# Values copied by ScalarE alone, both masks ahead of both halves of the scores, and the engines' lists that go with it

## Chip, cores, metric

The kernel runs on all 8 cores of one Trainium2 chip. Each core works on its own 640 tokens and exchanges nothing with the others. The time is device time of the slowest core in microseconds (us).

## What is computed

A block of windowed attention and feed-forward layers stands behind one layer of causal attention; both are closed by a layer norm. Cut to what matters here:

```python
x = layernorm(x + causal_attention(x))                  # "first attention", once
y = x
for i in range(6):                                      # 6 layers
    q, k, v = split(shift_tokens(y) @ Wqkv[i])          # 16 heads of 64
    q, k = rotary(l2norm(q) * qs[i]), rotary(l2norm(k) * ks[i])
    y = windowed_softmax_attention(q, k, v, window=32) @ Wo[i] + y
    h = layernorm(shift_tokens(y)) * g[i] + b[i]
    a, gate = split(h @ W1[i] + b1[i])                  # 341 wide each
    y = (a * gelu(gate)) @ W2[i] + b2[i] + y
x = layernorm(x + y)
```

## The kernel before

A core's 640 tokens are 5 tiles of 128, so 6 layers make 30 tiles, counted T = 0 to 29. The feed-forward part takes a layer's tiles in three chunks of 2, 2 and 1 tiles. No planner runs: each engine has a list, written by hand, of what it does in one step, and runs that list over and over for step s; an entry such as `at_tile(s - 18, scores, 0)` means "the first half of the scores of tile s - 18". All that counts is the order that comes out on each engine, since offsets of one list share a constant. In this text a step is named by the tile whose keys TensorE projects in it: step 0 to 4 of a layer. The chunks fall into steps 4, 1 and 3. Engines wait for each other by semaphores inside the pieces; an engine takes its pieces strictly in the order of its list.

Pieces that matter here:

- TensorE: `project_k`, `project_q` and `values` make k, q and v with weights split into a high and a low part (three products each). `turn_k`, `turn_q`, `turn_p`, `turn_o` transpose into two PSUM banks used in turn (`take_ring`, L292). `scores` (L653) writes a mask (L661, one product of 512 columns in bf16) into bank 4 or 5 and adds 32 small products (L665). `lower` (L676) takes off the maximum, `weigh` (L686) multiplies by the values, `outputs` (L695) by Wo. `mean`, `variance`, `spread`, `up` and `down` belong to a chunk; the first three and the scores share bank 4.
- ScalarE: copies out of PSUM (`copy_q`, `copy_k`, `copy_p`, `copy_o`, each in two halves), `square_k`, `square_q`, `exps`, `gates` (gelu), `fetch` (high part of the input, L836), and `round_weights` (L332), which rounds a piece of raw weights to its high part.
- VectorE: rotations (L1051, L1055), sums of squares (`sum_k`, `sum_q`), `floor_k`, `floor_q`, `top` (maximum of the scores, L1106), `total` (L1117) and `inverse` of the softmax, `share` (L1128), `scale_k` (L1101), and for a chunk `shift`, `centre` (writes `xc`, L1146), `add_eps` (writes `var`, L1151), `diagonal`, `normed`, `low_part`, `hidden`, `add_y`. `next_rot` (L345) scales a layer's rotary table.
- GpSimd: `add_k`, `add_q`, the norms by a power (`norm_k` L472, `norm_q` L477), `scale_q` (L490), `squares`, `deviation` (L501), and `split_weights` (the low part, L339).
- SyncE: in each step 16 transfers that move a tile's values into place (`move_v`, L407), then the load of the next piece of raw weights (L302). In step 1 that is Q of the next layer, in step 2 W1, in step 3 V, in step 4 K of the layer after. Two raw buffers are used in turn (K and W1, Q and V).

The values were copied out of PSUM by two engines: half 0 by ScalarE (L892), half 1 by VectorE (L1112). `move_v` waits for both halves.

Of the kernel before, what the change touches and what calls it, by code (L numbers as in the profile page):

```python
# [56 lines left out]
def build(nc, t):  # L57
    ctx = ExitStack()
    with ctx:
# [135 lines left out]
        STEPS = range(-3, ALL + 123)  # L195
# [182 lines left out]
        with nc.Block() as block:  # L378
# [50 lines left out]
            def _(pool):  # L429
# [78 lines left out]

                for s in STEPS:
                    at_tile(s - 81, add_k)  # L510
                    at_weights(s - 82, split_weights, W1_PIECE)
                    if s == -3:
                        rest_of_first()
                    at_tile(s - 81, add_q)
                    at_tile(s - 81, norm_k)
                    at_chunk(s - 80, squares)
                    at_chunk(s - 80, deviation)
                    at_tile(s - 81, norm_q)
                    at_tile(s - 81, scale_q)
                    at_weights(s - 80, split_weights, V_PIECE)  # L520
                    at_chunk(s - 94, last_deviation)
                    at_weights(s - 81, split_weights, K_PIECE)
                    at_weights(s - 81, split_weights, Q_PIECE)

            @block.tensor
            def _(pe):
# [125 lines left out]

                def scores(T, j):  # L653

                    o = T % SLOTS * P
                    take(pe, 4 + j, (exp_done, 2 * T + j + 1))
# [3 lines left out]
                    mask = maskw[:, 0:512] if T % TILES == 0 else maskw[:, 512:1024]  # L660
                    nc.tensor.matmul(ps[:, 4 + j, :], identb[:, :], mask, start=True, stop=True)  # L661
# [92 lines left out]

                for s in STEPS:
                    at_tile(s - 18, scores, 0)
                    at_tile(s - 19, turn_o, 0)
                    at_tile(s - 19, turn_o, 1)
                    at_tile(s - 18, scores, 1)
                    at_chunk(s - 17, up, 2)  # L760
                    at_tile(s - 18, lower, 0)
                    at_tile(s - 19, outputs)
                    at_chunk(s - 17, down)
                    at_tile(s - 17, values, 0)
                    at_tile(s - 17, values, 1)
                    at_chunk(s - 16, mean)
                    at_tile(s - 18, lower, 1)
                    at_tile(s - 16, project_k)
                    at_chunk(s - 16, variance)
                    at_tile(s - 18, turn_p, 0)  # L770
                    at_tile(s - 18, turn_p, 1)
                    at_chunk(s - 19, last_turn)
                    at_tile(s - 16, project_q, 0)
                    at_tile(s - 17, turn_k, 0)
                    at_tile(s - 17, turn_k, 1)
                    at_chunk(s - 16, spread)
                    at_tile(s - 16, project_q, 1)
                    at_tile(s - 18, weigh)
                    at_tile(s - 17, turn_q, 0)
                    at_tile(s - 17, turn_q, 1)  # L780
                    if s == -3:
                        rest_of_first()
                    at_chunk(s - 16, up, 0)
                    at_chunk(s - 16, up, 1)

            @block.scalar
            def _(act):
# [144 lines left out]
                for s in STEPS:  # L932
                    at_tile(s - 24, next_wo)
                    at_tile(s - 21, fetch_one_of, 4)
                    at_chunk(s - 22, next_ff)
                    at_tile(s - 21, fetch_one_of, 3)
                    at_tile(s - 21, fetch_one_of, 2)
                    at_tile(s - 22, copy_v, 0)
                    at_weights(s - 22, round_weights, W1_PIECE)
                    at_weights(s - 21, round_weights, V_PIECE)  # L940
                    at_tile(s - 23, exps, 1)
                    at_weights(s - 20, round_weights, K_PIECE)
                    if s == -3:
                        rest_of_first()
                    at_tile(s - 23, copy_p, 0)
                    at_tile(s - 23, copy_p, 1)
                    at_tile(s - 21, square_k)
                    at_tile(s - 22, copy_k, 0)
                    at_chunk(s - 21, gain)
                    at_tile(s - 22, copy_k, 1)  # L950
                    at_tile(s - 21, square_q)
                    at_tile(s - 22, copy_q, 0)
                    at_tile(s - 20, fetch_one_of, 1)
                    at_tile(s - 22, copy_q, 1)
                    at_chunk(s - 21, gates, 0)
# [4 lines left out]
                    at_chunk(s - 21, gates, 2)  # L960
                    at_tile(s - 22, exps, 0)
                    at_tile(s - 21, carry_k)
                    at_tile(s - 20, fetch_one_of, 0)

            @block.vector
            def _(dve):
# [245 lines left out]
                for s in STEPS:  # L1212
                    at_chunk(s - 57, add_y)
                    at_tile(s - 56, fetch_one_of, 2)
                    at_tile(s - 57, floor_q)
                    at_chunk(s - 56, shift)
                    at_tile(s - 56, fetch_one_of, 3)
                    at_tile(s - 56, fetch_one_of, 1)
                    at_tile(s - 56, fetch_one_of, 4)
                    at_tile(s - 56, fetch_one_of, 0)  # L1220
# [7 lines left out]
                    at_tile(s - 53, next_rot)  # L1228
                    at_tile(s - 58, inverse)
                    at_chunk(s - 56, normed)  # L1230
                    at_tile(s - 56, rotate_k0)
                    at_tile(s - 56, rotate_k1)
                    at_chunk(s - 56, low_part)
                    at_tile(s - 58, share)
                    at_tile(s - 56, rotate_q0)
                    at_tile(s - 56, rotate_q1)
                    at_tile(s - 57, top, 0)
                    at_tile(s - 56, sum_k)
                    at_tile(s - 57, top, 1)
# [101 lines left out]
```

## Time and profile before

| | |
|---|---|
| median of 3 runs | 628.17 us (628.15 to 628.49) |
| the profiled execution | 628.61 us |
| its span, first to last instruction, slowest core | 626.8 us |
| spans of the 8 cores | 623.7 to 626.8 us |
| busy: TensorE, VectorE, GpSimd, ScalarE | 567.3, 505.2, 467.0, 413.0 us |

The span is that of the core whose trace is read below. Busy time is the time in which an engine worked on an instruction; products overlap in TensorE, so its busy share is not a measure of how much faster it could be. A whole layer in the middle takes 90.7 us; the first 60 us or so are the first attention and the filling of the lists, and at the end the lists drain.

### The profile page before, as it was taken

The numbers are of one execution on the slowest core, as the hardware profiler recorded it, in microseconds if no ns is written. First come the engines' busy times: TensorE is split into PE (matmuls) and PEld (weight loads), VectorE is DVE, ScalarE is ACT, GpSimd is POOL, SyncE is SP. The second block draws the span as 40 slices with busy tenths as digits, with TensorE's granted clock in tenths as the row PEclk, the third lists the DMA queues.
The fourth block names the chain that finished last, engine by engine and source line by source line (L and its number), as shares of the span: only waits on it lengthen the run. The fifth ranks groups of instructions, "written<-read, shape, count | busy, mean of one in ns | idle before, by whom it ended". The sixth has DMA issues, their size and how long they took to land.

```text
span 626.8 us, 17685 instructions; the slowest of 8 cores (623.7 to 626.8 us)
## 1 busy us (share of the span) xinstructions
PE 567.3 (91%) x6675; PEld 469.9 (75%) x6675; DVE 505.2 (81%) x872; ACT 413.0 (66%) x696; POOL 467.0 (75%) x234
## 2 busy tenths in 40 slices
PE   4955899999999999999999999999999999999774
PEld 2644688788788878888788888788787787887563
DVE  0758999899888798988898998897988898987334
ACT  3613676868778867778857688777778677776321
POOL 7447898877888877898877888877888876777001
PEclk9977999999999999999999999999999999999985
DMA  7320433254433344343363334243332223221200
GB/s 213 113 84 24 111 91 101 75 114 105 107 82 100 81 111 116 91 101 82 80 120 108 87 100 103 70 118 107 93 93 50 69 70 97 72 57 44 52 1 21
DMA packets 34590, 55.09 MB, mean 88 GB/s; under 512 B 9806, under 2 KB 14156, under 8 KB 34508
## 3 DMA queue, kind: packets, MB, share of 16 engines
q1 hardware_dynamic: 31258, 50.45, 31.8%
q10 hardware_dynamic: 3250, 3.52, 1.9%
q8 instruction: 55, 0.90, 0.6%
q14 instruction: 27, 0.22, 0.1%
HBM read 22.14 MB, written 0.33 MB: 36 GB/s over the span
## 4 chain that ended last, share of the span: by engine, by line
PE 44%; POOL 22%; DVE 16%; issue 13%; ACT 2%; DMA 1%; SPq 1%; DVEq 0%; POOLq 0%
PE ps L604 9%; POOL rn L477 7%; POOL rn L472 7%; PE ps L665 6%; POOL t L490 5%; PE ps L695 4%; DVE t L1055 3%; PE ps L686 3%; PE ps L625 3%; PE ps L740 3%; PE ps L627 2%; PE ps L626 2%; DVE t L1051 2%; PE ps L729 2%; DVE ss L1083 2%
## 5 line engine op out<-in xcount | busy, mean ns | idle before, releaser
L472 POOL TENSOR_TENSOR rn<-ss,half 128x16 f32<-128x16 f32 x30 | 87.3, 2910 | 19.4 <-DVE ss L1092 17.8
L477 POOL TENSOR_TENSOR rn<-ss,half 128x16 f32<-128x16 f32 x30 | 87.1, 2904 | 9.8 <-DVE ss L1096 9.8
L1051 DVE TENSOR_TENSOR t<-ps,rot 128x1024 f32<-128x1024 f32 x60 | 73.2, 1219 | 16.8 <-ACT sq L863 14.6
L485 POOL TENSOR_TENSOR t<-t 128x1024 f32<-128x1024 f32 x30 | 71.1, 2369 | 19.8 <-DVE t L1055 19.7
L481 POOL TENSOR_TENSOR t<-t 128x1024 f32<-128x1024 f32 x30 | 73.2, 2439 | 13.2 <-DVE t L1055 13.1
L1055 DVE TENSOR_TENSOR t<-ps,rot 128x512 f32<-128x512 f32 x120 | 76.6, 680 | 0.0
L604 PE MATMUL ps<-ident,t 128*128 128x128 f32 x480 | 64.2, 276 | 8.4 <-POOL t L490 7.9
L886 ACT COPY kpad<-ps 64x512 f32<-64x512 f32 x120 | 69.7, 581 | 3.0 <-PE ps L604 0.8
L604 PEld LDWEIGHTS ps<-ident,t 128*128 128x128 f32 x480 | 53.6, 141 | 20.3 <-POOL t L490 12.3
L665 PE MATMUL ps<-kpad,qT 128*32 128x128 f32 x1920 | 64.9, 276 | 0.0
L625 PE MATMUL ps<-wqk_lo,xs_hi 128*128 128x512 f32 x120 | 54.2, 451 | 11.2 <-DVE xs_lo L1032 11.2
L686 PEld LDWEIGHTS ps<-vbd,pT 128*32 128x32 f32 x1920 | 52.4, 112 | 13.6 <-issue 13.6
L686 PE MATMUL ps<-vbd,pT 128*32 128x128 f32 x1920 | 60.3, 279 | 2.5 <-DMA vbd<-vsb 1.4
L665 PEld LDWEIGHTS ps<-kpad,qT 128*32 128x32 f32 x1920 | 48.8, 109 | 16.3 <-issue 16.3
L490 POOL TENSOR_TENSOR t<-t,rn 128x1024 f32<-128x1024 f32 x30 | 57.1, 1904 | 4.6 <-POOL rn L477 0.4
L695 PEld LDWEIGHTS ps<-oT,wo 128*128 128x128 f32 x480 | 58.2, 192 | 1.6 <-issue 0.9
L695 PE MATMUL ps<-oT,wo 128*128 128x128 f32 x480 | 58.5, 275 | 0.7 <-ACT oT L846 0.7
L846 ACT COPY pT<-ps 128x512 f32<-128x512 f32 x60 | 32.3, 591 | 36.0 <-PE ps L604 35.8
L846 ACT COPY oT<-ps 128x512 f32<-128x512 f32 x60 | 32.2, 590 | 30.2 <-PE ps L604 30.2
L911 ACT ACTIVATE prob<-ps 128x512 f32<-128x512 f32 x60 | 35.9, 598 | 23.1 <-PE ps L676 22.8
L1106 DVE TENSOR_REDUCE nmax<-ps 128x8 fp32r<-128x512 f32 x60 | 41.2, 686 | 10.8 <-PE ps L665 9.8
L627 PE MATMUL ps<-wqk_hi,xs_hi 128*128 128x512 f32 x120 | 48.0, 400 | 0.0
(133 smaller groups left out, 1427.9 us busy)
## 6 DMA issues: line engine op xcount, KB each, us to landing
vbd<-vsb SPq DMA_DIRECT2D x480, 64.0 KB, 2.0
raw<-in_wqkv SPq DMA_DIRECT2D x18, 512.0 KB, 4.1
rot<-in_rot SPq DMA_DIRECT2D x6, 640.0 KB, 4.8
wo<-in_wo ACTq DMA_DIRECT2D x5, 512.0 KB, 4.1
raw<-in_w SPq DMA_DIRECT2D x6, 341.0 KB, 3.2
qk_sc<-in_qk_sc SPq DMA_DIRECT2D x6, 128.0 KB, 6.2
w<-in_w ACTq DMA_DIRECT2D x5, 128.0 KB
t<-in_xT SPq DMA_DIRECT2D x1, 512.0 KB, 4.2
```

The costliest lines, as they stand in the source:

```text
L472: nc.gpsimd.tensor_tensor(rn[:, T % 2, 1, :], ss[:, T % 2, 1, :], half[:, :], ALU.pow).then_inc(k_norm, 1)
L477: nc.gpsimd.tensor_tensor(rn[:, T % 2, 0, :], ss[:, T % 2, 0, :], half[:, :], ALU.pow).then_inc(q_norm, 1)
L481: nc.gpsimd.tensor_tensor(t1[:, 1, :], t1[:, 1, :], t2[:, 1, :], ALU.add).then_inc(k_added, 1)
L485: nc.gpsimd.tensor_tensor(t1[:, 0, :], t1[:, 0, :], t2[:, 0, :], ALU.add).then_inc(q_added, 1)
L490: nc.gpsimd.tensor_tensor(by_head(t1[:, 0, :]), by_head(t1[:, 0, :]), per_head(rn[:, T % 2, 0, :]), ALU.mult).then_inc(q_ready, 1)
L604: mm = nc.tensor.transpose(ps[:, bank, m * P:(m + 1) * P], src[:, o:o + P], ident[:, :])
L625: nc.tensor.matmul(ps[:, bank, :], xs_hi[:, T % 2, :], lo, start=True, stop=False)
L665: mm = nc.tensor.matmul(ps[w * WIN:(w + 1) * WIN, 4 + j, (m % 4) * P:(m % 4 + 1) * P], qT[:, T % 2, m, w * WIN:(w + 1) * WIN], kpad[:, m, ...
L686: mm = nc.tensor.matmul(ps[w * WIN:(w + 1) * WIN, 4 + m // 4, (m % 4) * P:(m % 4 + 1) * P], pT[:, m, w * WIN:(w + 1) * WIN], vbd[:, T % 2, ...
L695: mm = nc.tensor.matmul(ps[:, 1, 0:P], wo[:, m, :], oT[:, m, :], start=(m == 0), stop=(m == PAIRS - 1))
L1051: nc.vector.tensor_tensor(by_head(t1[:, g, :]), src, cos, ALU.mult).then_inc(done, 1)
L1055: nc.vector.tensor_tensor(by_head(t2[:, g, :])[:, :, e:e + DH // 2], src[:, :, DH // 2 - e:DH - e], sin, ALU.mult).then_inc(done, 1)
```

## The change

1. VectorE's `copy_v` is gone; ScalarE's list has `copy_v` for both halves.
2. TensorE: the masks of both halves are a piece of their own, `masks`. Before, TensorE's order was scores 0 (with its mask), `turn_o` 0 and 1, scores 1 (with its mask). Now it is `masks`, `turn_o` 0 and 1, scores 0, scores 1. `up` 1 moves from ahead of the scores to behind them, `lower` 1 from behind `mean` to ahead of `values`, `mean` and `spread` stand between two halves of other work.
3. The lists are written anew for this. On ScalarE the rounding of Q's weights stands first in a step, between the two halves of `copy_o`; that of K comes a step later; `exps` 1 is ahead of `copy_v`; `carry_k` is behind `copy_q`. On VectorE `total` is ahead of `scale_k` and `add_eps`; `floor_k` is behind all of `hidden`; `floor_q` ahead of `add_y`; `inverse` behind `normed`; the scaling of the rotary table three steps later. On GpSimd all splits of weights stand between `scale_q` and `add_k`.

SyncE's program and the pieces themselves are the same. In the diff the constants in `s - n` differ by a shift that is common to a whole list (TensorE -2, ScalarE -7, VectorE +4, GpSimd +10), so only differences within a list count.

```diff
+                def masks(T):
+
+                    mask = maskw[:, 0:512] if T % TILES == 0 else maskw[:, 512:1024]
+                    for j in range(2):
+                        take(pe, 4 + j, (exp_done, 2 * T + j + 1))
+                        nc.tensor.matmul(ps[:, 4 + j, :], identb[:, :], mask, start=True, stop=True)
+
                 def scores(T, j):
 
                     o = T % SLOTS * P
-                    take(pe, 4 + j, (exp_done, 2 * T + j + 1))
                     pe.wait_ge(copied["q"], 2 * T + j + 1)
                     pe.wait_ge(copied["k"], (2 * T + j + 1) * COPIES["k"])
                     pe.wait_ge(k_carried, T // SLOTS + 1)
-                    mask = maskw[:, 0:512] if T % TILES == 0 else maskw[:, 512:1024]
-                    nc.tensor.matmul(ps[:, 4 + j, :], identb[:, :], mask, start=True, stop=True)
...
@@ TensorE, the new list (in part)
+                    at_tile(s - 16, scores, 1)
+                    at_chunk(s - 15, up, 1)
+                    at_chunk(s - 15, up, 2)
+                    at_tile(s - 16, lower, 0)
+                    at_tile(s - 17, outputs)
+                    at_chunk(s - 19, last_turn)
+                    at_chunk(s - 15, down)
+                    at_tile(s - 16, lower, 1)
+                    at_tile(s - 15, values, 0)
+                    at_chunk(s - 14, mean)
+                    at_tile(s - 15, values, 1)
+                    at_tile(s - 14, project_k)
...
+                    at_chunk(s - 14, up, 0)
+                    at_tile(s - 15, masks)
+                    at_tile(s - 16, turn_o, 0)
+                    at_tile(s - 16, turn_o, 1)
+                    at_tile(s - 15, scores, 0)
@@ ScalarE, the new list (in part); before, rounding Q stood so:
-                    at_tile(s - 23, copy_o, 0)
-                    at_tile(s - 23, copy_o, 1)
-                    at_weights(s - 21, round_weights, Q_PIECE)
-                    at_chunk(s - 21, gates, 1)
...
+                    at_weights(s - 14, round_weights, Q_PIECE)
+                    at_tile(s - 17, copy_o, 1)
+                    at_tile(s - 14, fetch_one_of, 1)
+                    at_chunk(s - 15, gates, 1)
+                    at_chunk(s - 15, gates, 2)
+                    at_tile(s - 16, exps, 0)
...
+                    at_tile(s - 16, exps, 1)
+                    at_tile(s - 17, next_wo)
+                    at_tile(s - 15, copy_v, 0)
+                    at_weights(s - 14, round_weights, K_PIECE)
+                    at_tile(s - 15, copy_v, 1)
...
+                    at_chunk(s - 14, gates, 0)
+                    at_tile(s - 16, copy_o, 0)
@@ VectorE: the copy, and the stretch around it
-                def copy_v(T, h):
-                    after(dve, v_moved, T * V_MOVES)
-                    dve.wait_ge(turned["v"], 2 * T + h + 1)
-                    nc.vector.tensor_copy(vsb[:, T % 2, h * 512:(h + 1) * 512], ps[:, ring_bank["v", T, h], :]).then_inc(v_copied[h], 1)
...
-                    at_chunk(s - 56, centre)
-                    at_tile(s - 57, copy_v, 1)
-                    at_tile(s - 57, scale_k)
-                    at_chunk(s - 56, add_eps)
-                    at_chunk(s - 97, last_sum)
-                    at_tile(s - 58, total)
-                    at_chunk(s - 56, diagonal)
...
+                    at_chunk(s - 60, centre)
+                    at_tile(s - 62, total)
+                    at_tile(s - 61, scale_k)
+                    at_chunk(s - 60, add_eps)
+                    at_chunk(s - 60, diagonal)
+                    at_tile(s - 60, next_rot)
@@ GpSimd, the new list (in part)
+                    at_tile(s - 91, scale_q)
+                    at_weights(s - 90, split_weights, Q_PIECE)
...
+                    at_weights(s - 90, split_weights, V_PIECE)
+                    at_weights(s - 90, split_weights, K_PIECE)
+                    at_weights(s - 91, split_weights, W1_PIECE)
+                    at_tile(s - 90, add_k)
```

## Rows read from the trace of the kernel before

**Rows 1.** Busy time in one whole layer: length, engines' busy us, clock, DMA, GB/s.
```profile
core 3: us, PE busy (x) PEld busy (x) DVE busy (x) ACT busy (x) POOL busy (x), PEclk, DMA share, GB/s
187.20:277.90 90.70, 87.86 (x1104) 74.00 (x1102) 79.96 (x135) 68.23 (x115) 74.88 (x36) 1.00 0.38 99
```

**Rows 2.** Waits of TensorE, whole span: line, releaser, total us, times, longest.
```profile
PE ps L625 <- DVE xs_lo L1032: 11.2, 12, 7.4
PE ps L604 <- POOL t L490: 7.9, 16, 1.0
PE ps L661 <- DVE on L1128: 5.1, 13, 0.4
```

**Rows 3.** Timeline, TensorE, step 2 to 3: start, us, what, [idle before, releaser].
```profile
346.78 1.09 PE L604 MATMUL ps<-ident,t 128*128 128x128 f32 x8
348.26 0.39 PE L661 MATMUL ps<-maskw,identb 128*128 128x512 bf16 x1 [0.39 <-DVE on L1128]
348.58 1.08 PE L665 MATMUL ps<-kpad,qT 128*32 128x128 f32 x32
349.59 1.09 PE L604 MATMUL ps<-ident,on 128*128 128x128 f32 x8
350.52 0.38 PE L661 MATMUL ps<-maskw,identb 128*128 128x512 bf16 x1
...
363.47 1.09 PE L604 MATMUL ps<-ident,t 128*128 128x128 f32 x8 [0.70 <-POOL t L490]
```

**Rows 4.** Timeline of VectorE, rotary table in step 1, then step 2 to 3.
```profile
324.05 1.49 DVE L345 TENSOR_TENSOR rot<-rot,qk_sc 128x1280 f32<-128x1280 f32 x1 [0.59 <-DMA qk_sc<-in_qk_sc]
...
350.44 0.68 DVE L1106 TENSOR_REDUCE nmax<-ps 128x8 fp32r<-128x512 f32 x1
...
355.77 0.29 DVE L1146 TENSOR_TENSOR xc<-ysh,ps 128x128 f32<-128x128 f32 x1 [0.24 <-PE ps L703]
355.97 0.68 DVE L1112 COPY vsb<-ps 128x512 f32<-128x512 f32 x1
356.57 1.22 DVE L1101 TENSOR_TENSOR t<-t,rn 128x1024 f32<-128x1024 f32 x1
357.70 0.15 DVE L1151 TENSOR_SCALAR var<-ps 128x1 f32<-128x1 f32 x1
357.77 1.21 DVE L1117 TENSOR_REDUCE den<-prob 128x16 f32<-128x1024 f32 x1
```

**Rows 5.** Timeline of GpSimd, the same stretch.
```profile
357.94 0.56 POOL L501 TENSOR_TENSOR rstd<-var,half 128x1 f32<-128x1 f32 x1 [1.40 <-DVE var L1151]
```

**Rows 6.** Timeline of SyncE's queue, step 1 of two layers: transfers issued.
```profile
242.01 0.57 SPq L302 DMA_DIRECT2D raw<-in_wqkv  x1
...
320.83 10.54 SPq L407 DMA_DIRECT2D vbd<-vsb  x16
331.42 0.56 SPq L302 DMA_DIRECT2D raw<-in_wqkv  x1
```

**Rows 7.** Transfers by line: count, KB each, median us from issue to landing.
```profile
raw<-in_wqkv SPq DMA_DIRECT2D x18, 512.0 KB, 4.1
```

**Rows 8.** Timeline of ScalarE: copies of values and outputs, rounding of Q.
```profile
318.66 0.59 ACT L892 COPY vsb<-ps 128x512 f32<-128x512 f32 x1 [1.80 <-PE ps L627]
...
332.56 1.07 ACT L846 COPY oT<-ps 128x512 f32<-128x512 f32 x2 [0.38 <-PE ps L604]
...
350.34 1.07 ACT L846 COPY oT<-ps 128x512 f32<-128x512 f32 x2 [1.68 <-PE ps L604]
351.44 1.04 ACT L332 CAST wqk_hi<-raw 128x1024 fp32r<-128x1024 f32 x1
```

**Rows 9.** Timeline of TensorE: `outputs` in the steps of rows 6.
```profile
244.28 1.95 PE L695 MATMUL ps<-oT,wo 128*128 128x128 f32 x16
...
335.06 1.95 PE L695 MATMUL ps<-oT,wo 128*128 128x128 f32 x16
```

**Rows 10.** Busy time and clock around a pause of TensorE in the first attention.
```profile
34.60:36.90 2.30, 0.00 (x0) 0.00 (x0) 2.24 (x4) 0.27 (x1) 2.07 (x2) 1.00 0.00 0
36.90:43.40 6.50, 4.06 (x18) 3.72 (x18) 2.99 (x9) 0.27 (x1) 1.12 (x3) 0.50 0.70 202
```

More of the change, by code:

```diff
@@ L193, in build @@
         PIECE_STEP = {K_PIECE: -4, Q_PIECE: -3, W1_PIECE: -2, V_PIECE: 0}
-        STEPS = range(-3, ALL + 123)
+        STEPS = range(-3, ALL + 121)
         def tile_at(s, behind):
@@ L755, in _ @@
                 for s in STEPS:
[L756 to L771, printed above, removed]
-                    at_chunk(s - 19, last_turn)
[L773 to L776, printed above, removed]
@@ new lines, in _ @@
+                    at_tile(s - 14, project_q, 0)
+                    at_tile(s - 15, turn_k, 0)
+                    at_chunk(s - 14, spread)
+                    at_tile(s - 15, turn_k, 1)
+                    at_tile(s - 14, project_q, 1)
+                    at_tile(s - 16, weigh)
+                    at_tile(s - 15, turn_q, 0)
+                    at_tile(s - 15, turn_q, 1)
+                    at_chunk(s - 14, up, 0)
+                    at_tile(s - 15, masks)
+                    at_tile(s - 16, turn_o, 0)
@@ L932, in _ @@
                 for s in STEPS:
[L933 to L941, printed above, removed]
@@ new lines, in _ @@
+                    at_tile(s - 14, fetch_one_of, 0)
+                    at_tile(s - 16, exps, 1)
[3 more added lines that the diff above has]
+                    at_tile(s - 15, copy_v, 1)
+                    at_chunk(s - 15, next_ff)
+                    at_weights(s - 15, round_weights, W1_PIECE)
+                    at_weights(s - 14, round_weights, V_PIECE)
+                    at_tile(s - 16, copy_p, 0)
@@ L958, in _ @@
-                    at_weights(s - 21, round_weights, Q_PIECE)
-                    at_chunk(s - 21, gates, 1)
[L960 to L963, printed above, removed]
+                    at_tile(s - 15, copy_q, 1)
+                    at_tile(s - 15, carry_k)
+                    at_chunk(s - 14, gates, 0)
+                    at_tile(s - 16, copy_o, 0)
             @block.vector
@@ L1245, in _ @@
-                    at_tile(s - 56, sum_q)
+                    at_chunk(s - 61, low_part)
+                    at_tile(s - 63, share)
+                    at_tile(s - 61, rotate_q0)
+                    at_tile(s - 61, rotate_q1)
+                    at_tile(s - 62, top, 0)
+                    at_tile(s - 61, sum_k)
+                    at_tile(s - 62, top, 1)
+                    at_chunk(s - 61, hidden, 0)
+                    at_chunk(s - 61, hidden, 1)
+                    at_chunk(s - 61, hidden, 2)
@@ new lines, in _ @@
+                    at_tile(s - 61, floor_k)
+                    at_tile(s - 61, sum_q)
+                    at_tile(s - 63, add_x)
+                    at_tile(s - 61, floor_q)
+                    at_chunk(s - 61, add_y)
+                    at_tile(s - 60, fetch_one_of, 2)
+                    at_chunk(s - 60, shift)
+                    at_tile(s - 60, fetch_one_of, 0)
+                    at_tile(s - 60, fetch_one_of, 3)
+                    at_chunk(s - 103, last_sum)
+                    at_tile(s - 60, fetch_one_of, 4)
```

81 lines of the change are left out of this document (25 added, 56 removed).

## Prediction

> **What bounds the kernel now.** I read the busy time by layer first. In a whole layer TensorE is busy 87.86 of 90.70 us at a granted clock of 1.00 (2.4 GHz), and no other engine is above 80 [rows 1]. So as long as TensorE's work stays as it is, a layer can get at most 2.84 us shorter; nothing limits how much longer it gets. Second, TensorE's waits in total [rows 2]: 11.2 us for the low part of the input (7.4 of it once, ahead of the first layer), 7.9 for the scaled queries from GpSimd (16 times), 5.1 for the shared output (`on`) from VectorE (13 times). The 16 and 13 are one loop: `weigh` on TensorE, `share` and the rotations on VectorE, the norms on GpSimd, `turn_q` on TensorE one step later. Third, the timelines of that loop from step 2 to step 3 of a layer: TensorE waits for `share` ahead of its first mask and a step later 0.70 us for the scaled queries [rows 3]; GpSimd, on the way to them, waits 1.40 for the variance from VectorE [rows 5]; VectorE reaches that variance only when its own list lets it [rows 4]. Last, the queues of SyncE and ScalarE around the weights' transfers [rows 6 to 9].
>
> **The copies.** The removed copy occupies VectorE for 0.60 us (its row to the next one [rows 4]); 30 of them are 18 us. ScalarE's copy of the same size takes 0.59 [rows 8], so 30 add 18 us to an engine with 22 us free per layer [rows 1]. Neither price is on the path by itself; what counts is the order.
>
> **Rounding Q's weights.** This is the largest term. `round_weights` of Q is now first in ScalarE's list of a step, behind `copy_o` half 0 and ahead of `copy_o` half 1 of the step before. Before, it stood behind half 1 of the next step: the row at 351.44 follows the row at 350.34 [rows 8]. So it moves from there to just behind the first of the two copies at 332.56, 18 us earlier. Its data don't move: SyncE issues the 16 transfers of the values (320.83, 10.54 us) and then this load at 331.42 [rows 6]; landing takes 4.1 us [rows 7]: 335.5. ScalarE comes to it at about 333.1 to 333.7 and stands. That it doesn't pass a waiting instruction shows in the row at 350.34: it stood 1.68 us for TensorE with a rounding behind it whose load, issued at 331.42, had landed long before. Then 1.04 for the rounding [rows 8], 0.54 for the second half of `copy_o`, some 0.1 of hand-over: 337.2. Behind it wait `copy_o` 1, the gates and `exps`; `outputs` on TensorE needs the copy and stood at 335.06 [rows 9]: 2.2 late. SyncE may start later too: ScalarE now copies, rounds K and copies, 318.66 + 0.59 + 1.04 + 0.59 = 320.9 against 320.83; I add 0.2, so 2.4. In the layer before, the load went out at 242.01 and `outputs` stood at 244.28: 247.8, so 3.5 late. The loads of layers 2 to 5 (counted from 0) meet this; the two whose rows stand here give 2.4 and 3.5, and I take the other two like the first: 3 x 2.4 + 3.5 = 10.7, about 11 us. Bounds: nothing, if ScalarE comes later than 335.5 by itself, to 4 x 3.7 = 15. Layer 1's load goes out while the pipeline fills; I put it at nothing, 3.5 at most.
>
> **VectorE's order.** Masks and the turns of `on` now stand ahead of scores 0. After `share`, TensorE begins the first mask at 348.26, scores 0 at 348.58 [rows 3]. Now two masks and eight turns come between: at most 2 x 0.32 + 0.93 = 1.57 instead of 0.32, so scores 0 ends near 350.8 to 350.9 instead of 349.66. VectorE was free for the first maximum at 350.44 without waiting [rows 4], so it waits some 0.4, and all behind it moves by that. It gets 0.24 back where it waited for the mean before `xc`. Between `xc` and `var` stood copy (0.60) and `scale_k` (1.13); now `total` (a 1.21 us instruction, about 1.13 to the next) and `scale_k`: + 0.53 [rows 4]. Together 0.7 on the variance, for which GpSimd waits already [rows 5]; its norm, the scaling and `turn_q` follow, and TensorE waits there already [rows 3]. It happens from step 2 to 3 of five layers and from 0 to 1 of the last (in the other layers the Q term covers 0 to 1). 6 x 0.7 = 4.2. Bounds: the row nearest below is the wait TensorE has there now, 0.70 each, that could go instead (-4); above, 1.0 each (6). I take 4.2, since each part has its own row.
>
> **Small parts.** A mask to its scores takes 0.32 [rows 3]; no row shows two masks in succession, so the pair saves between nothing and a third of that, up to 3 us in 30 tiles. Only where TensorE bounds does it count: I take -1. `lower` 1 and `mean` change places with products that TensorE does anyway: nothing, and if VectorE's `ysh` comes late, the 0.70 wait at `turn_q` hides it. The scaling of the rotary table (1.49, of which the order in step 1 made a 0.59 wait for its load [rows 4]) moves to step 4; there VectorE otherwise waits for TensorE: nothing, 1.5 per layer without that cover. K's rounding comes a step later with its load long landed; splits on GpSimd move by a step ahead of additions that wait for VectorE: nothing. Prologue, final norm and stores keep their order: nothing, 1 either way.
>
> **The clock.** TensorE's stall for Q is 2 to 3.5 us in one piece. At 34.60 it did nothing for 2.30 us at clock 1.00; the 6.50 us behind that ran at 0.50, which is 1.2 GHz [rows 10]. One such stretch in work that TensorE bounds costs up to 3.25. The bounds are nothing and 4 x 3.25 = 13 on the slowest core; I take one, 3.2.
> The Trainium skill (TensorE: Matmul & The Clock Gate, section "What's actually happening") says that half clock is the default state and that activity releases it. The trace agrees at 34.60; by that rule alone each of the four stalls would cost the 3.25 and the sum would be 9.8 higher, the third rival below.
>
> **Sum.** 11 + 4.2 - 1 + 3.2 = 17.4 on the profiled execution's span of 626.8: 644.2. That execution took 628.61, 1.8 around its span and 0.44 over the median of the runs; on the median, 628.17 + 17.4 = 645.6.
>
> **Rivals.**
> 1. ScalarE isn't held up: the load has landed when it comes to round Q, because the copies of the values start earlier than I think or the gates hold ScalarE longer. Against it: 335.5 against 333.7. Then 4.2 - 1 remain: 631.4 (629.5 to 637).
> 2. Faster, and this too needs Q's load in time. One mechanism: in the loop from `weigh` to `turn_q` the 0.60 that leaves VectorE shortens the way to the variance, and TensorE's waits for the scaled queries and `share` (13.0 together [rows 2]) go. Half of them and the masks' 1 give 620.7. It decides at `var`: that row must come sooner behind `xc` than 1.73 us (357.70 - 355.97) plus the earlier mean. Against it: `total`, longer than the copy, now stands in the copy's place.
> 3. The clock falls at all four stalls: 645.6 + 9.8 = 655.4. For it: the stalls are as long as the 2.30 of rows 10 or longer. Against it: TensorE is dense on both sides of them.
> 4. That the values come late because ScalarE copies both halves: `weigh` uses them a whole step later, 18 us, against 10.5 for the issues and a few for landing; I give it nothing.
>
> **How the numbers follow.** Forecast (Q held up, clock falls at none to two stalls, 638 to 652): 0.60. Clock at nearly all (652 to 662): 0.16. Rival 1: 0.10. Rival 2: 0.09. Rivals 1 and 2 cancelling: 0.05. About 0.2% is what a measurement of this kernel can tell from no change. Faster 0.09, same 0.05, slower 0.86. The range of 630 to 660 takes in the forecast, three quarters of the clock's case and nearly all of rival 1; 0.2 lies outside it.
>
> **What would show it.** Right: ScalarE idle 1.5 us or more for the raw weights ahead of Q's rounding in step 1 to 2, four times; TensorE waiting for `copy_o` ahead of `outputs`, four times 2 to 3.5 us; GpSimd's wait for the variance longer than 1.40; TensorE's wait for the scaled queries above 7.9 in total; the first maximum now waiting for scores. Wrong: no wait for raw weights on ScalarE; `var` closer behind `xc`; a whole layer of 90.7 us or less. Half clock inside a layer would show the fourth term.

## The result and the profile after

The changed kernel takes 657.08 us (median of 4 executions, 653.44 to 661.17) against 628.16 for the kernel before: a ratio of 1.046 [1.039, 1.053], slower by about 29 us. The forecast was 645.6 with a range of 630 to 660. The profiled execution took 655.01 us with a span of 653.2; the spans of the cores now lie between 639.5 and 653.2, where before they lay within about 3 us of each other. Some executions on 8 cores are disturbed on one half of the chip; times and ratios below are of undisturbed ones, while the expectations that quote 637.57 for e3 had counted a disturbed one in.

The waits over the whole span, slowest core (line, releaser, total us, times, longest); the rows of TensorE answer to [rows 2]:

```profile
ACT wqk_hi L332 <- DMA raw<-in_wqkv: 13.2, 4, 3.9
PE ps L625 <- DVE xs_lo L1038: 14.7, 11, 6.9
PE ps L604 <- POOL t L490: 10.8, 17, 1.1
PE ps L699 <- ACT oT L851: 10.1, 4, 3.4
PE ps L707 <- DVE ysh L1141: 7.2, 13, 1.0
PE ps L658 <- DVE on L1129: 5.2, 13, 0.6
POOL rstd L501 <- DVE var L1152: 29.5, 18, 1.8
```

New are the first row (ScalarE stands for Q's raw weights, four times) and the fourth (TensorE stands ahead of `outputs` for the turned output that ScalarE has not copied, four times). The fifth was 1.8 us in 2 places in the kernel before, and the last was there

```profile
POOL rstd L501 <- DVE var L1151: 22.2, 18, 1.4
```

Where they come from, in step 1 to 2 of one layer: SyncE's queue, ScalarE and TensorE (start, us, what, [idle before, releaser]); they answer to [rows 6], [rows 8] and [rows 9].

```profile
334.81 11.23 SPq L407 DMA_DIRECT2D vbd<-vsb  x16
346.09 0.58 SPq L302 DMA_DIRECT2D raw<-in_wqkv  x1
```

```profile
345.49 0.58 ACT L851 COPY oT<-ps 128x512 f32<-128x512 f32 x1
349.85 1.04 ACT L332 CAST wqk_hi<-raw 128x1024 fp32r<-128x1024 f32 x1 [3.77 <-DMA raw<-in_wqkv]
350.80 0.58 ACT L851 COPY oT<-ps 128x512 f32<-128x512 f32 x1
```

```profile
351.52 3.75 PE L699 MATMUL ps<-oT,wo 128*128 128x128 f32 x16 [2.77 <-ACT oT L851]
...
363.27 0.50 PE L625 MATMUL ps<-wqk_lo,xs_hi 128*128 128x512 f32 x1 [3.86 <-DVE xs_lo L1038]
```

The load goes out at 346.09 behind the 16 transfers of the values and lands 3.76 later, at 349.85; until then ScalarE stands between the two halves of `copy_o`. `outputs` then takes 3.75 us instead of 1.95: TensorE has come back from its pause at half clock. The windows of this stretch (start and end, length, busy us of TensorE, its weight load, VectorE, ScalarE and GpSimd, then the granted clock, 0.50 being 1.2 GHz):

```profile
341.91:351.00 9.09, 6.84 (x101) 5.94 (x101) 6.53 (x9) 5.29 (x8) 7.15 (x3) 0.99 0.40 108
351.00:357.50 6.50, 5.98 (x23) 5.56 (x23) 2.45 (x6) 2.99 (x5) 4.65 (x2) 0.50 0.00 0
357.50:363.00 5.50, 1.91 (x8) 1.17 (x7) 4.46 (x3) 2.16 (x5) 5.36 (x3) 0.99 0.44 119
363.00:368.00 5.00, 4.73 (x18) 3.94 (x19) 2.73 (x4) 1.53 (x3) 0.07 (x1) 0.66 0.35 82
```

The clock falls twice: at the wait for the copy, and again behind the second wait, of 3.86 us for the low part of the input. That second wait is VectorE's (first fence) and GpSimd's doing:

```profile
358.99 1.87 DVE L1037 TENSOR_TENSOR xs_lo<-xT,xs_hi 64x128 fp32r<-64x128 f32 x1 [0.69 <-ACT xs_hi L842]
360.89 2.32 DVE L1038 TENSOR_TENSOR xs_lo<-xT,xs_hi 64x128 fp32r<-64x128 f32 x1
```

```profile
358.82 1.90 POOL L490 TENSOR_TENSOR t<-t,rn 128x1024 f32<-128x1024 f32 x1
360.68 2.39 POOL L339 TENSOR_TENSOR wqk_lo<-raw,wqk_hi 128x1024 fp32r<-128x1024 f32 x1
```

VectorE's two instructions take 0.28 and 0.29 us at most other places. Here each ends 0.14 us behind the instruction that GpSimd began just before it (360.86 and 360.72; 363.21 and 363.07): VectorE stood until GpSimd was done. Only cores 4 and 6 have it, the two with the longest spans.

**All steps in one table.** The start of `turn_q` in TensorE's timeline marks a step; the differences of these starts, in one layer in the middle (the one that begins near 220 to 240 us), are the steps' lengths in us. A name such as "1 to 2" means from `turn_q` of step 1 to that of step 2. The rows e1 to e12 are the runs of the next section.

```
                                       4 to 0  0 to 1  1 to 2  2 to 3  3 to 4
before                                  18.78   17.21   18.67   16.67   19.09
after, slowest core                     18.42   17.78   26.70   17.21   19.13
load first (e1)                         18.44   17.78   18.42   17.20   19.12
before, Q's rounding moved (e2)         18.78   17.20   23.28   16.69   19.08
before, copies on ScalarE (e3)          19.26   17.84   18.68   16.61   19.70
e1, total back (e4)                     18.43   17.92   18.42   16.85   19.26
e3, total first (e5)                    20.58   18.34   19.00   17.99   21.58
e1, var ahead of scale_k (e6)           18.41   18.55   18.42   17.79   19.86
e1, scores 0 ahead of turns (e7)        19.05   17.60   19.07   17.01   19.80
e6 and e7 (e8)                          19.01   18.36   19.01   17.61   20.55
before, TensorE's grouping (e9)         18.82   17.63   18.70   16.67   19.03
e1, mean back (e10)                     18.43   17.79   18.41   17.20   19.49
before, scores then turns (e11)         18.67   17.77   18.56   17.26   19.18
e10, copy and total back (e12)          18.42   17.30   18.42   16.67   19.01
```

On the slowest core the four steps 1 to 2 that begin with a load of Q are 22.75, 26.70, 29.60 and 22.70 us, against 18.42 to 18.60 in e1: 27.9 us more in four steps. From the first of these marks (111 us) to the last, all other steps together are 2.4 us longer than before, some shorter, some longer.

### The profile page after: what moved, and what is told of

The parts are those of the page before. It is cut to its first block, busy times and chain, and to the rows that moved or that the text cites. A ratio compares the mean times of both kernels' runs of the same rounds, so it can differ in the third digit from the quotient of the medians.

```text
span 653.2 us, 17625 instructions; the slowest of 8 cores (639.5 to 653.2 us)
## 1 busy us (share of the span) xinstructions
PE 572.1 (88%) x6675; PEld 479.5 (73%) x6675; DVE 496.7 (76%) x842; ACT 429.7 (66%) x726; POOL 469.8 (72%) x234
## 4 chain that ended last, share of the span: by engine, by line
PE 38%; POOL 18%; DVE 16%; issue 15%; SPq 7%; DMA 3%; ACT 3%; ACTq 0%; POOLq 0%; DVEq 0%
PE ps L604 8%; SPq L407 6%; POOL rn L477 6%; POOL rn L472 5%; PE ps L669 5%; PE ps L699 4%; POOL t L490 4%; DVE ss L1089 3%; PE ps L744 3%; PE ps L625 2%; DMA raw<-in_wqkv 2%; PE ps L690 2%; DVE on L1129 2%; PE ps L627 2%; PE ps L626 2%
## 5 line engine op out<-in xcount | busy, mean ns | idle before, releaser
L604 PE MATMUL ps<-ident,t 128*128 128x128 f32 x480 | 67.0, 277 | 12.3 <-POOL t L490 10.8
L699 PE MATMUL ps<-oT,wo 128*128 128x128 f32 x480 | 65.3, 295 | 10.1 <-ACT oT L851 10.1
L699 PEld LDWEIGHTS ps<-oT,wo 128*128 128x128 f32 x480 | 63.5, 209 | 11.7 <-issue 11.4
L490 POOL TENSOR_TENSOR t<-t,rn 128x1024 f32<-128x1024 f32 x30 | 57.9, 1929 | 4.6 <-POOL rn L477 0.4
L669 PE MATMUL ps<-kpad,qT 128*32 128x128 f32 x1920 | 58.6, 274 | 1.5 <-ACT kpad L880 1.5
L690 PE MATMUL ps<-vbd,pT 128*32 128x128 f32 x1920 | 58.6, 274 | 0.8 <-DVE ysh L1166 0.7
L690 PEld LDWEIGHTS ps<-vbd,pT 128*32 128x32 f32 x1920 | 50.7, 110 | 11.4 <-issue 11.4
L669 PEld LDWEIGHTS ps<-kpad,qT 128*32 128x32 f32 x1920 | 50.6, 110 | 6.8 <-issue 4.9
L626 PE MATMUL ps<-wqk_hi,xs_lo 128*128 128x512 f32 x120 | 48.9, 407 | 0.0
```

The source lines that it names most:

```text
L490: nc.gpsimd.tensor_tensor(by_head(t1[:, 0, :]), by_head(t1[:, 0, :]), per_head(rn[:, T % 2, 0, :]), ALU.mult).then_inc(q_ready, 1)
L604: mm = nc.tensor.transpose(ps[:, bank, m * P:(m + 1) * P], src[:, o:o + P], ident[:, :])
L669: mm = nc.tensor.matmul(ps[w * WIN:(w + 1) * WIN, 4 + j, (m % 4) * P:(m % 4 + 1) * P], qT[:, T % 2, m, w * WIN:(w + 1) * WIN], kpad[:, m, ...
L690: mm = nc.tensor.matmul(ps[w * WIN:(w + 1) * WIN, 4 + m // 4, (m % 4) * P:(m % 4 + 1) * P], pT[:, m, w * WIN:(w + 1) * WIN], vbd[:, T % 2, ...
L699: mm = nc.tensor.matmul(ps[:, 1, 0:P], wo[:, m, :], oT[:, m, :], start=(m == 0), stop=(m == PAIRS - 1))
```

## The experiments

**e1: the load of Q ahead of the transfers.** ScalarE's order stays as changed; SyncE issues the load before it waits for the values.

```diff
+                    if i == 1 and l + 1 < LAYERS:
+                        load_piece(sp, l + 1, Q_PIECE)
                     if tile_at(s, 1) is not None:
                         move_v(tile_at(s, 1))
```

> The changed kernel, but SyncE issues the load of Q's weights ahead of the 16 transfers of the values instead of behind them (some 10.5 us sooner); nothing else differs. Theory (the load isn't there when ScalarE comes to it, and the half clock and the late input follow from that): ScalarE's wait for raw weights ahead of Q's rounding is gone, TensorE's wait for copy_o ahead of outputs is under 1 us in total, clock 1.00 in all whole layers, 631.5 us (629 to 634): before, plus 0.6 in step 0 to 1 and 0.5 in step 2 to 3 of five layers, less 0.4 in step 4 to 0 of six. Rival (the rounding's own 1.04 us ahead of copy_o half 1, and the new orders of TensorE and VectorE, cost most of it): 640 to 650, TensorE still waiting for copy_o.

631.44 us, ratio 1.0056 [1.0043, 1.0068]: the theory. No wait for Q's raw weights is left on ScalarE, this much for `copy_o` on TensorE:

```profile
PE ps L701 <- ACT oT L853: 0.2, 1, 0.2
```

The steps 1 to 2 are 18.42 to 18.60, and on none of the eight cores does the clock fall in them or an `xs_lo` take longer than 0.29. So 25.6 of the 28.9 us hang on the place of one load behind 16 transfers; 3.3 are left.

**e2: the kernel before, with only Q's rounding moved.**

```diff
-                    at_tile(s - 23, copy_o, 1)
-                    at_weights(s - 21, round_weights, Q_PIECE)
+                    at_weights(s - 20, round_weights, Q_PIECE)
+                    at_tile(s - 23, copy_o, 1)
```

> The kernel before with one edit: the rounding of Q's weights on ScalarE stands between the two halves of copy_o one step sooner, as in the changed kernel; the load, the copies of the values, the masks and all other lists as before. Theory: this alone makes ScalarE wait four times 2.5 to 4 us for the raw weights, TensorE four times 2 to 3.5 us for copy_o with half clock behind it, 645 to 657 us. Rival (copies, masks and VectorE's order cost it): under 636 us.

650.05 us, ratio 1.0351 [1.0333, 1.0370]: the theory. One entry of one list, 22 us. The rest of the change is not needed for it.

```profile
ACT wqk_hi L332 <- DMA raw<-in_wqkv: 20.3, 5, 6.4
PE ps L695 <- ACT oT L846: 13.0, 5, 4.5
```

Four of ScalarE's five waits stand ahead of `outputs` as in the changed kernel; the longest, 6.4, lies at 70 us, while the pipeline fills.

**e3: the kernel before, with only the copies moved.**

```diff
                     at_tile(s - 22, copy_v, 0)
+                    at_tile(s - 22, copy_v, 1)
...
-                    at_tile(s - 57, copy_v, 1)
```

The first list is ScalarE's, the second VectorE's.

> The kernel before with one edit: ScalarE copies both halves of the values (half 1 right behind half 0), VectorE none. Theory (VectorE's 0.60 us between xc and var stand on the way from weigh to turn_q): the variance comes 0.6 us sooner behind xc, TensorE's wait for the scaled queries falls from 7.9 to 3 or less in total, 624 us (622 to 626.5). Rival (ScalarE, waiting for the second half, delays exps and total, or share and the fetch end last anyway): 627.5 to 631 us.

637.07 us, ratio 1.0143 [1.0128, 1.0159]. Theory and rival both missed: the copies alone cost 9 us. Steps 0 to 1 and 3 to 4, with the variance of a chunk of two tiles, lose 0.6 each; in 4 to 0 TensorE waits 0.36 for ScalarE's second `exps`, late behind two copies. VectorE's and GpSimd's timelines there, and TensorE's wait that follows:

```profile
287.34 0.42 DVE L1147 TENSOR_TENSOR xc<-ysh,ps 128x256 f32<-128x256 f32 x1 [0.19 <-PE ps L703]
287.68 1.22 DVE L1102 TENSOR_TENSOR t<-t,rn 128x1024 f32<-128x1024 f32 x1
290.06 0.16 DVE L1152 TENSOR_SCALAR var<-ps 128x2 f32<-128x2 f32 x1 [1.17 <-PE ps L709]
```

```profile
287.84 1.52 POOL L495 TENSOR_TENSOR sqc<-xc 128x256 f32<-128x256 f32 x1 [1.34 <-DVE xc L1147]
```

```profile
289.42 0.61 PE L709 MATMUL ps<-mean_c,sqc 128*128 128x1 f32 x4 [0.52 <-POOL sqc L495]
```

The same place in the kernel before, VectorE and GpSimd:

```profile
284.08 0.68 DVE L1112 COPY vsb<-ps 128x512 f32<-128x512 f32 x1
284.68 1.26 DVE L1101 TENSOR_TENSOR t<-t,rn 128x1024 f32<-128x1024 f32 x1
```

```profile
284.24 0.61 POOL L495 TENSOR_TENSOR sqc<-xc 128x256 f32<-128x256 f32 x1 [1.34 <-DVE xc L1146]
```

GpSimd's squares (L495) take 0.61 us beside VectorE's copy out of PSUM and 1.52 beside `scale_k`, which reads two operands from SBUF. The copy had stood between them. VectorE is 0.60 earlier, and then waits 1.17 for the variance that waits for the squares.
The Trainium skill (SBUF — State Buffer, section "Who interferes with whom") says that a VectorE instruction with two SBUF inputs and a GpSimd instruction that reads SBUF shut each other out, whichever comes second waiting for the whole of the first, and that a `tensor_reduce`, or an instruction with at most one SBUF input outside the modes that use two ports, does not. The traces of this case agree: 0.61 beside the copy and (e5) beside `total`, 1.52 beside `scale_k`, and in the changed kernel 1.87 and 2.32 for an instruction of 0.28.

**e5: e3 with `total` between `xc` and `scale_k`.** The changed kernel has this order too.

```diff
                     at_chunk(s - 56, centre)
+                    at_tile(s - 58, total)
                     at_tile(s - 57, scale_k)
                     at_chunk(s - 56, add_eps)
-                    at_tile(s - 58, total)
```

> The kernel before with both copies of the values on ScalarE and, on VectorE, `total` moved from behind `add_eps` to right behind `centre`. With the copies alone 637.57 us were measured, and there the squares of the chunks of 256 columns on GpSimd took 1.53 us each instead of 0.61, beside VectorE's `scale_k` that now started right behind `xc`; TensorE's variance waited 7.7 us for them. Theory (the removed copy out of PSUM was what kept `scale_k` away from the squares; `total`, with one input, will do so too): the squares take 0.61 again, TensorE's wait for them is under 2.5 us in total, and the time is 629.5 to 634, since `var` still comes up to 0.53 us later by the longer instruction. Rival (ScalarE's second exps come late behind two copies, and the squares only fill a wait that is there anyway): TensorE's wait for the exps stays near 2.8 us and the time at 636 to 639. The Trainium skill (SBUF — State Buffer, section "Who interferes with whom") says that a VectorE instruction with two SBUF inputs and a GpSimd instruction that reads SBUF exclude each other and that a `tensor_reduce` does not contend; by that the squares would be 0.61 here.

669.13 us, ratio 1.0658 [1.0636, 1.0680]. The part on the squares held, the time did not. All squares of 256 columns are back at 0.61:

```profile
L495 POOL TENSOR_TENSOR sqc<-xc x18: 398/612/617, 104.3 to 648.4; 128x256 f32<-128x256 f32 x12, 128x128 f32<-128x128 f32 x6
```

(the durations are least, median and largest in ns). But `total` needs both halves of the softmax's numerators, and in this list ScalarE makes the second half behind both copies:

```profile
DVE den L1118 <- ACT prob L911: 35.0, 29, 2.1
```

So copies, `total` and `exps` belong together: in the changed kernel, with `exps` 1 ahead of the copies, this wait is 0.5 us in one place. No run moved `exps` alone.

**e4: e1 with `total` back behind `add_eps`,** so that `scale_k` follows `xc` directly.

```diff
-                    at_tile(s - 62, total)
                     at_tile(s - 61, scale_k)
                     at_chunk(s - 60, add_eps)
+                    at_tile(s - 62, total)
```

> As e1_load_first, and on VectorE total stands behind add_eps again instead of ahead of scale_k. Theory (total in place of the copy is what made the variance later): var comes 1.1 us sooner behind xc than in e1_load_first, step 0 to 1 and step 2 to 3 each about 0.55 us shorter in five layers, 626 us (624 to 628.2). Rival (the first maximum, waiting for scores behind the two masks and the turns, sets the length): within 1.5 us of e1_load_first.

631.32 us, ratio 1.0045 [1.0032, 1.0058]: no gain. GpSimd's wait for the variance fell from 29.5 to 19.2 us, yet the squares of 256 columns took 1.53 again. The table shows both: 2 to 3, where the chunk has 128 columns and the squares stay at 0.40, gets 0.35 shorter; 0 to 1 and 3 to 4, with 256 columns, 0.14 longer each.

**e6: e1 with `var` ahead of `scale_k`.**

```diff
-                    at_tile(s - 61, scale_k)
                     at_chunk(s - 60, add_eps)
+                    at_tile(s - 61, scale_k)
```

> The changed kernel with Q's load ahead of the moves of the values (631.44 us measured so) and, on VectorE, `add_eps` moved ahead of `scale_k`. Theory (the rest over the kernel before is `var`, which comes late behind `total` and `scale_k`): GpSimd's wait for the variance falls from 29.5 us to 20 or less, TensorE's for the scaled queries from 10.6 to 7 or less, and the time is 627 to 629.5. Rival 1 (the rest lies in the first maximum, which waits for scores behind masks and turns): 630.5 to 632. Rival 2 (`scale_k` comes too late for the turns of K): TensorE waits for the scaled keys from VectorE, 632 to 635.

641.9 us, ratio 1.0225 [1.0212, 1.0239]: none of the three expected cases. `scale_k` now starts just ahead of GpSimd's power that follows `var`:

```profile
293.71 0.16 DVE L1154 TENSOR_SCALAR var<-ps 128x2 f32<-128x2 f32 x1 [0.87 <-PE ps L715]
293.79 1.23 DVE L1109 TENSOR_TENSOR t<-t,rn 128x1024 f32<-128x1024 f32 x1
```

```profile
293.95 1.62 POOL L503 TENSOR_TENSOR rstd<-var,half 128x2 f32<-128x2 f32 x1 [1.54 <-DVE var L1154]
```

1.62 instead of 0.70, in eleven of the twelve chunks of two tiles. The collision has only moved from the squares to the power.

**e7: e1 with the first half of the scores ahead of the turns; e8: e6 and e7 together.**

```diff
                     at_tile(s - 15, masks)
+                    at_tile(s - 15, scores, 0)
                     at_tile(s - 16, turn_o, 0)
                     at_tile(s - 16, turn_o, 1)
-                    at_tile(s - 15, scores, 0)
```

> The changed kernel with Q's load ahead of the moves of the values (631.44 us measured so) and, on TensorE, `scores` half 0 back ahead of the two turns of `on`, behind the pair of masks. Theory (the first maximum waits for scores that now stand behind eight turns, and all of VectorE behind it, the mean's input too, comes later): VectorE's wait of the maxima falls from 13.9 us to about 10, TensorE's wait of the mean for `ysh` from 7.2 us to 2 or less, and the time is 626.5 to 629.5. Rival (`var` alone decides): the mean's wait goes, but the time stays at 630.5 to 632.

> The changed kernel with all three: Q's load ahead of the moves, `add_eps` ahead of `scale_k`, and `scores` half 0 ahead of the turns of `on`. If late variance and late first maximum are two delays in succession in one loop, both gains add up: 623 to 627.5, below the kernel before. If one of them covers the other: as the better of the two alone, within 0.8 us. If neither is on the path: 630.5 to 632.

e7: 640.45 us, ratio 1.0198 [1.0184, 1.0212], neither theory nor rival. The waits that were meant to fall fell (maxima 13.9 to 6.3, the mean for `ysh` 7.2 to 1.8), and another came:

```profile
PE ps L671 <- ACT kpad L882: 6.9, 15, 1.5
```

L882 is `carry_k`, which in the changed list comes behind `copy_q` of the same tile, and in the list before one tile earlier. The turns of `on` in front of the scores hide it. Scores in two runs with turns between them also take longer: from the first mask to what follows the second scores 3.35 us against 3.07 in e1 (one record of a mask is missing in both), and even steps without the wait (4 to 0 is 18.72 in every second layer) are 0.3 longer. e8: 651.28 us, none of the three cases but the sum of both losses (10.5 and 9.0 us) on e1.

**e9 and e11: the kernel before with TensorE's order alone.**

```diff
-                    at_tile(s - 18, scores, 0)
+                    at_tile(s - 18, masks)
                     at_tile(s - 19, turn_o, 0)
                     at_tile(s - 19, turn_o, 1)
+                    at_tile(s - 18, scores, 0)
                     at_tile(s - 18, scores, 1)
```

> The kernel before with TensorE's part of the change alone: both masks, then the eight turns of `on`, then both halves of the scores in one run. Everything else keeps its place (the copies, the mean behind both halves of the values, Q's rounding, the carry of the keys). In the kernel before the stretch from the first mask to the end of the scores took 3.57 us, in the changed one 3.30 us. Theory (with masks and scores grouped TensorE saves 0.27 us in every step, and what the changed kernel loses again it loses by its other orders): four of the five steps of a layer get 0.25 to 0.35 shorter and the two in which TensorE waits for VectorE get no longer: 30 x 0.27 = 8 us at most, 5 as forecast: 620 to 625.5. Rival (the first maximum on VectorE waits for scores behind the turns, and the steps with a waiting TensorE lose what the others save): 627 to 631.

> The kernel before with both masks, then both halves of the scores, then the eight turns of `on`. Theory (the run of scores is what saves, and this way the first maximum isn't late either): 619 to 625. Rival 1 (the second half of the scores comes before ScalarE has copied the second half of the queries, or `outputs` before the copies of the turned output): TensorE waits 0.4 to 1 us per step for ScalarE, and the time is 630 to 645. Rival 2 (the saving is paid back by VectorE in the steps where TensorE waits for it): 626.5 to 629.

e9: 630.6 us, ratio 1.0034 [1.0021, 1.0047]; the rival, in the time. VectorE's maxima wait 26.1 us in 30 places (9.8 in 18 before), no step is more than 0.06 shorter in the middle layers, and 0 to 1 is 0.4 longer. From the first mask to what follows the scores TensorE does save 0.29 (3.29 us against 3.58), but in the steps 4 to 0 and 1 to 2 `outputs` takes 2.04 us instead of 1.78 right behind; what holds it there no run shows. e11: 635.0 and 635.1 us; rival 1: TensorE waits 10.2 us in 19 places for the copies of the turned output. Grouping the masks is worth nothing by itself.

**e10: e1 with `mean` behind both halves of the values; e12: that, and VectorE copies again.**

```diff
                     at_tile(s - 15, values, 0)
-                    at_chunk(s - 14, mean)
                     at_tile(s - 15, values, 1)
+                    at_chunk(s - 14, mean)
```

> The changed kernel with Q's load ahead of the moves of the values (631.44 us measured so) and `mean` back behind both halves of the values on TensorE. There TensorE waited 7.2 us in 13 places for `ysh` ahead of the mean, 0.6 each. Theory (that wait is new and is on the path; it disappears behind the second half of the values): 626 to 629. Rival (VectorE's chain is what ends last; the mean comes later, `xc` and the variance with it, and TensorE waits for the scaled queries instead): the mean's wait falls under 2 us, TensorE's wait for the queries rises from 10.6 us by as much as half or more, 630 to 632.5.

632.15 us, ratio 1.0060 [1.0047, 1.0072]; the rival, in the time. The wait of the mean for `ysh` fell from 7.2 to 1.8 us and the one for the scaled queries rose from 10.6 to 12.8: TensorE waits later for the same chain.

```diff
@@ ScalarE
-                    at_tile(s - 15, copy_v, 1)
@@ VectorE
                     at_chunk(s - 60, centre)
-                    at_tile(s - 62, total)
+                    at_tile(s - 61, copy_v, 1)
                     at_tile(s - 61, scale_k)
                     at_chunk(s - 60, add_eps)
+                    at_tile(s - 62, total)
```

> The changed kernel with Q's load ahead of the moves and `mean` behind both halves of the values (632.15 us measured so), and now VectorE copies the second half of the values again, behind `centre`, with `total` back behind `add_eps`. What is left of the change is the pair of masks, the place of `up` and the orders of ScalarE and GpSimd. Theory (the copy of 0.60 us out of PSUM is the cheapest thing that keeps `scale_k` off the squares; without it VectorE either disturbs the squares, as in the copies alone, or pays 1.13 us for `total` there): the variance comes 0.53 us sooner, the steps 0 to 1 and 2 to 3 get about 0.5 us shorter each and 3 to 4 about 0.4, so 1.4 x 5.7 = 8 us at most and 5 to 8 as forecast: 624 to 627.5, below the kernel before. Rival (the first maximum, late behind masks and turns, is what holds these steps, and the copy only moves the wait): 629.5 to 632.5.

625.36 us (625.15 to 626.13), ratio 0.9954 [0.9940, 0.9968]: the theory, and below both kernels. Against e10 the steps 0 to 1, 2 to 3 and 3 to 4 are 0.49, 0.53 and 0.48 us shorter. Waits of this kernel (e12):

```profile
POOL rstd L503 <- DVE var L1158: 21.9, 18, 1.3
PE ps L606 <- POOL t L492: 8.1, 16, 0.9
PE ps L660 <- DVE on L1135: 5.0, 13, 0.4
```

The last two are those of the kernel before to within 0.2 us [rows 2]. So in the changed order the copies on ScalarE cost 6.8 us (632.15 less 625.36), since `total` has to stand where the copy stood.

## Why the prediction was right, and where it was not

- **Q held up: right, in its place and in its size.** Forecast 10.7 us in four layers; TensorE's wait for `copy_o` is 10.1 in four places (1.97 to 3.36 each). Layer 1 does not meet it, as forecast. e1 and e2 show that the place of the rounding behind a late load is the cause.
- **The clock: "I take one, 3.2" is the step that failed.** How often and how much can be read apart, since the clock stayed at 1.00 in some of the same stalls. Core 5, two steps 1 to 2, and `outputs` in each:

```profile
242.29:265.65 23.36, 20.02 (x222) 16.95 (x222) 16.14 (x24) 15.67 (x26) 18.16 (x7) 0.93 0.34 89
338.20:359.74 21.54, 18.41 (x223) 15.63 (x223) 14.76 (x24) 14.76 (x25) 17.35 (x7) 1.00 0.33 89
```

```profile
251.79 3.42 PE L699 MATMUL ps<-oT,wo 128*128 128x128 f32 x16 [2.64 <-ACT oT L851]
...
347.92 2.02 PE L699 MATMUL ps<-oT,wo 128*128 128x128 f32 x16 [2.88 <-ACT oT L851]
```

  Take off 18.42 (this step in e1) and the wait: 23.36 - 18.42 - 2.64 = 2.30 with the fall, 21.54 - 18.42 - 2.88 = 0.24 without. A fall costs 2.06 us, less than the 3.25 I took from [rows 10]. Of the 32 such stalls on the eight cores it fell in 25, and the length of the wait does not say where (it fell at a wait of 1.97 us and stayed at one of 2.88). Of what the prediction quotes from the Trainium skill (TensorE: Matmul & The Clock Gate, section "What's actually happening"), half clock as the default state, the trace shows this much: 25 of 32, and a fall such as core 5's at 2.06 and not 3.25. On the slowest core it fell in all four: 4 x 2.06 = 8.2. In its two longer steps half clock also lasted about twice as long as in core 5's. The step at 242.66, and core 5's:

```profile
251.80:258.60 6.80, 5.72 (x22) 5.30 (x23) 2.45 (x6) 3.55 (x6) 4.39 (x2) 0.50 0.01 2
258.60:264.00 5.40, 3.56 (x16) 2.56 (x15) 4.24 (x5) 2.16 (x5) 5.26 (x3) 1.00 0.41 121
...
251.30:254.70 3.40, 2.91 (x14) 2.94 (x14) 2.08 (x4) 2.95 (x5) 1.61 (x1) 0.50 0.03 5
254.75:265.00 10.25, 9.56 (x90) 7.56 (x93) 6.89 (x10) 6.28 (x12) 9.35 (x4) 1.00 0.40 100
```

  That cost 1.0 more here, and 2.5 more in the step at 341.91, where the clock fell once more behind the wait for `xs_lo` (each step less 18.42, its waits, 0.24 and 2.06). So the clock took 11.7 instead of 3.2.
- **A term was missing, and it hangs on the clock:** the waits for `xs_lo`, beyond the 0.26 they have anyway 1.58 and 3.60 us, 5.2 in all on the slowest core. In all 32 stalls GpSimd's scaling (L490) begins 7.22 to 7.30 us behind the start of `outputs`. VectorE's first `xs_lo` begins 4.53 us behind that start where the clock stayed, 5.93 to 6.19 in the 22 falls such as core 5's, and 7.30 to 7.47 in the three with the long half clock, one on core 4 and two on core 6. Core 5, with `outputs` at 251.79:

```profile
257.72 0.28 DVE L1037 TENSOR_TENSOR xs_lo<-xT,xs_hi 64x128 fp32r<-64x128 f32 x1 [0.69 <-ACT xs_hi L842]
...
259.01 1.91 POOL L490 TENSOR_TENSOR t<-t,rn 128x1024 f32<-128x1024 f32 x1
```

  So `xs_lo` meets GpSimd only where half clock has held TensorE back long enough. Why it lasted in these three stalls, and why it fell in 25 and not in 32, stays open. With this the clock's case is 16.9 us, above the 13.0 that stood as the upper bound.
- These make 10.1 + 8.2 + 3.5 + 5.2 = 27.0 of the 27.9 us in the four steps; the rest is the 0.24 in each.
- **VectorE's order: one part right, another not.** "Together 0.7 on the variance". From `xc` to `var` it is 2.46 us now (380.48 to 382.94) against 1.93 [rows 4]: the forecast 0.53. But `xc` stands 7.50 us behind the first mask, as before (7.51): the maximum does start 0.38 later, and VectorE's shorter way behind it gives all of that back, not 0.24. Steps 2 to 3 got about 0.53 longer and steps 0 to 1 0.53 to 0.75, once 0.19. I had let the Q term cover 0 to 1, but Q's stall lies in 1 to 2.
- **"Paired masks ... I take -1": wrong both ways.** Steps 4 to 0 got at least 0.34 shorter in every layer, and steps 1 to 2, seen in e1 without Q's stall, 0.25 in all layers but one. e9 shows that the grouping of masks and scores alone does not bring that; which of the other orders does was not run alone (a candidate is `up` 1 behind the scores: in e1 `outputs` takes 1.78 us and not the 2.04 of e9). e12 keeps these gains.
- **Sum of the orders:** forecast 4.2 - 1 = 3.2, and rival 1 631.4; e1 measures 3.3 and 631.44. That they meet is luck: over all layers e1 is 5.8 us longer in steps 0 to 1, 2 to 3 and 3 to 4 and 3.8 shorter in the others. Both terms were too small, and their errors partly cancel; what is left of the 3.3 lies ahead of the first step or behind the last and is not assigned.
- **"Neither price is on the path by itself": wrong.** The 0.60 that left VectorE bought nothing since something must keep `scale_k` off GpSimd's squares: without a substitute 9 us (e3; 2.5 of them in steps 4 to 0, with the late `exps`), with `total` as one 6.8 (e10 to e12). Rival 2 fell at the row that it named: `var` comes later behind `xc`, not sooner (its 1.73 counts from the copy's row; from `xc` it was 1.93). Rival 4, the values late, did not show: TensorE has no wait of note for them.
- **The range** held 657.08, by the clock's case; the likeliest value was 11.5 us too low, of which 8.5 are the clock's (8.2 + 3.5 - 3.2) and 5.2 the term that was missing; the other terms give some 2 back. That the third rival's 655.4 comes so near is partly luck: it prices each of the four falls 1.2 too high and knows neither the long half clock nor the waits for `xs_lo`.

## What to carry to other kernels

When an entry moves in a list, look at what its data wait for, not only at what it takes: here one rounding moved ahead of a copy stands for a load that is queued behind 16 transfers, and 25.6 us come back when the load is issued first. Before an instruction leaves VectorE, look which GpSimd instruction ran beside it, and what will run beside it then: a copy out of PSUM or a reduction may be there as a shelter for GpSimd. A stall of TensorE is to be priced with a fall of the clock on the slowest core, and with what comes late behind it.

## What the runs showed that was not expected

An instruction of 0.28 us on VectorE took 2.32 beside a GpSimd instruction that had started 0.21 before it, and a power of 0.70 us on GpSimd took 1.62 beside one of VectorE that had started 0.16 before it. The sign was there in the kernel before, in VectorE's groups by shape (line, operation, count, busy us, mean ns):

```profile
L1170 DVE TENSOR_TENSOR xn_lo<-xn,xn_hi 128x256 fp32r<-128x256 f32 x12 | 6.3, 522 | 1.2 <-ACT xn L921 1.2
L1170 DVE TENSOR_TENSOR xn_lo<-xn,xn_hi 128x128 fp32r<-128x128 f32 x6 | 4.6, 762 | 1.0 <-ACT xn L921 1.0
```

The instruction of half the width took half as long again: in the middle layers it ends 0.14 or 0.15 us behind the scaling that GpSimd had begun before it, and with GpSimd idle, at the end of the kernel, it takes 0.29. And the granted clock fell at pauses of TensorE of 1.97 to 3.92 us in 25 stalls and stayed in seven others of 1.82 to 2.88, in the same program and execution.
